# A ring of three PSUM slots for the hidden layer, and scaled copies of V made on GpSimd, in an attentional factorization machine

### Which function is being tuned?

```python
F, K, H, VOCAB = 32, 64, 64, 12500            # x is (32, 2048), all float32
V = emb_v[x]                                  # (32, 2048, 64)
iu, ju = np.triu_indices(F, k=1)              # 496 pairs
VV = V[iu] * V[ju]
hid = relu(einsum('pbk,kh->pbh', VV, at_w) + at_b)
score = einsum('pbh,ho->pbo', hid, at_h)
pooled = sum(VV * score, axis=0)
logit = pooled @ p + w0 + sum(w1[x], axis=0)
return sigmoid(logit)
```

### What does the change do?

- `Z` has three PSUM slots instead of two. The turn of the next fill has no PSUM tile of its own: it takes a slot of this ring before round 8, and round 10 waits for ScalarE's copy of it.
- The turn is made of 32 matmuls of 64x64 with a piece of the identity instead of 8 transposes of 128x128.
- The sums over p are 64 matmuls of 128x32 at the end of the fill before, instead of 32 of 128x64 spread over four visits. They go to the PSUM tile that later takes the scores (`SG`, one for each parity), so VectorE masks them before the scores begin, and the scores need no clearing matmuls.
- `pV` is made by GpSimd with two multiplications ahead of the fill's gathers, instead of by ScalarE with four activations.
- A step of products is two instructions of 128x(up to 1,984) instead of four of half that size; `X` and `H` have four slots of double size; the steps run in plain order, and the scores are taken after rounds 3, 7, 11 and 15.
- One joined table of embeddings and `w1` is stored, in two halves that VectorE and ScalarE join before the first fill; before there were two tables, joined within the first fill. The first turn waits for all 16 gathers, before for 8.

```diff
-SCORED_AFTER = {7: (0, 1), 9: (2, 3), 15: (4, 5)}
-GRAMS_AFTER = (3, 5, 11, 13)
-X_SLOTS, Z_SLOTS, H_SLOTS = 8, 2, 8
+TURN_BEFORE = 8
+SCORED_AFTER = {3: (-1, (6, 7)), 7: (0, (0, 1)), 11: (0, (2, 3)), 15: (0, (4, 5))}
+X_SLOTS, H_SLOTS, Z_SLOTS = 4, 4, 3
...
-        S = ps("S", [128, GROUP, FIELDS])
-        G = ps("G", [128, GROUP, FIELDS])
-        TR = ps("TR", [128, 2, COLS])
+        SG = [ps(f"SG{i}", [128, GROUP, FIELDS]) for i in range(2)]
...
+            def keep_pv(t, parity):
+                pool.wait_ge(v_ready, t + 1)
+                pool.wait_ge(gram_ready, t)
+                pool.nop(nofuse=True)
+                for half in range(2):
+                    nc.gpsimd.tensor_scalar(pV[:, :, half, :, :], V[parity][:, :, :].rearrange("p b (i c) -> p b c i", c=2),
+                                            pmask[:, half:half + 1], None, ALU.mult).then_inc(pv_ready, 1)
             def refill(t, parity):
-                pool.wait_ge(rows_turned, 2 * (t - 1))
+                pool.wait_ge(rows_turned, t - 1)
+                keep_pv(t - 2, parity)
                 pool.wait_ge(w1_kept, 2 * (t - 3))
                 gather(t, parity, table)
...
-                for g in groups:
+                for g in range(2):
                     for m in range(FILL_M):
-                        last = nc.tensor.transpose(TR[:, g, 128 * m:128 * m + 128],
-                                                   embs[:, g * FILL_M + m, 1:1 + 2 * EMB], ident[:, :])
+                        at = 64 * (g * FILL_M + m)
+                        for lo in (0, 64):
+                            for half in range(2):
+                                last = nc.tensor.matmul(Z[64 * half:64 * half + 64, slot, lo // 64, at:at + 64],
+                                                        rows[parity][lo:lo + 64, g * FILL_M + m, half, EMB_AT:EMB_AT + EMB],
+                                                        ident[lo:lo + 64, lo:lo + 64], start=True, stop=True)
...
-                for b in range(at, at + GROUP // len(GRAMS_AFTER)):
+            def grams(t, parity):
+                pe.wait_ge(pv_ready, 2 * t + 2)
+                if not (isinstance(t, int) and t <= 1):
+                    pe.wait_ge(prod_ready, t - 1)
+                for b in range(GROUP):
                     for g in range(2):
-                        last = nc.tensor.matmul(G[64 * g:64 * g + 64, b, :],
-                                                pV[parity][:, g, b, :, :, :].rearrange("p h c i -> p (h c i)"),
-                                                V[parity][:, g, b, :], start=(b == 0), stop=(b == GROUP - 1),
-                                                skip_group_check=True)
+                        for half in range(2):
+                            at = 32 * (2 * g + half)
+                            last = nc.tensor.matmul(SG[parity][at:at + 32, b, :],
+                                                    pV[:, g * GROUP + b, half, :, :].rearrange("p c i -> p (c i)"),
+                                                    V[parity][:, g * GROUP + b, :], start=(b == 0), stop=(b == GROUP - 1),
+                                                    skip_group_check=True)
...
             def products(t, parity, first, last):
                 for r in range(ROUNDS):
+                    if r == TURN_BEFORE and not last:
+                        pe.wait_ge(hid_ready, ROUNDS * t + TURN_BEFORE - Z_SLOTS + 1)
+                        turn(t + 1, 1 - parity, TURN_SLOT)
+                    hidden(t, r, first, last)
                     if r in SCORED_AFTER:
-                        if r == min(SCORED_AFTER):
-                            clear_scores(t, first)
...
+                    if r == ROUNDS - 1 and not last:
+                        grams(t + 1, 1 - parity)
```

More of the change, by code:

```diff
@@ L40, with z_slot, z_before @@
 COLS = GROUP * FIELDS
-ORDER = [(s, g) for four in (0, 4) for g in range(2) for s in range(four, four + 4)]
-SCORED_AFTER = {7: (0, 1), 9: (2, 3), 15: (4, 5)}
-LAST_STEPS, LAST_AFTER = (6, 7), 1
-GRAMS_AFTER = (3, 5, 11, 13)
-BATCHES = 4
-X_SLOTS, Z_SLOTS, H_SLOTS = 8, 2, 8
+TURN_BEFORE = 8
+SCORED_AFTER = {3: (-1, (6, 7)), 7: (0, (0, 1)), 11: (0, (2, 3)), 15: (0, (4, 5))}
+LAST_STEPS = (6, 7)
+X_SLOTS, H_SLOTS, Z_SLOTS = 4, 4, 3
 ROW = EMB + 1
-EMB_AT, W1_AT = (1, 0), (0, EMB)
+W1_AT, EMB_AT = 0, 1
 TAB_ROWS = VOCAB // 128
 TAB_TAIL = VOCAB - 128 * TAB_ROWS
-JOINS = ((0, 48), (48, TAB_ROWS))
+HALF_ROWS = ((0, TAB_ROWS // 2), (TAB_ROWS // 2, TAB_ROWS))
 def segments(s):
     n = FIELDS - 1 - 2 * s
-    return [(s, FIELDS - n, n, 0), (STEPS * 2 - 1 - s, n, FIELDS - n, GROUP * n)]
+    return [(s, FIELDS - n, n, 0), (STEPS * 2 - 1 - s, n, FIELDS - n, 2 * GROUP * n)]
+def z_slot(r):
+    return (r if r < TURN_BEFORE else r + 1) % Z_SLOTS
+TURN_SLOT = TURN_BEFORE % Z_SLOTS
+FIRST_TURN_SLOT = 2
+def z_before(r):
+    if r == 2:
+        return -3
+    if r < 2:
+        return r - 2
+    return r - 2 if TURN_BEFORE <= r < TURN_BEFORE + 2 else r - 3
 def afm_kernel(nc, r_x, emb_v, at_w, at_b, at_h, p, w0, w1, out):
@@ L68, in afm_kernel @@
     AX = mybir.AxisListType
-    table = [nc.dram_tensor(f"table{half}", (VOCAB, ROW), fp32, kind="Internal").ap() for half in range(2)]
+    table = nc.dram_tensor("table", (VOCAB, ROW), fp32, kind="Internal").ap()
     ctx = ExitStack()
@@ L136, in afm_kernel @@
         idx_staged = sem("idx_staged")
-        raw_loaded = sem("raw_loaded")
+        raw_loaded = [sem(f"raw_loaded{k}") for k in range(2)]
         tail_loaded = sem("tail_loaded")
-        rows_joined = [sem(f"rows_joined{half}") for half in range(2)]
-        table_stored = [sem(f"table_stored{half}") for half in range(2)]
+        rows_joined = [sem(f"rows_joined{k}") for k in range(2)]
+        table_stored = sem("table_stored")
         small_loaded = sem("small_loaded")
@@ L149, in afm_kernel @@
         w1_first = sem("w1_first")
-        first_rows = [sem(f"first_rows{g}") for g in range(2)]
+        first_rows = sem("first_rows")
         second_rows = sem("second_rows")
@@ L203, in _ @@
[L203 to L213, removed]
+            main = 128 * TAB_ROWS
@@ new lines, in _ @@
+            sp.dma_start(tail[:, W1_AT:W1_AT + 1], w1[main:VOCAB, :]).then_inc(tail_loaded, 16)
+            sp.wait_ge(tail_loaded, 32)
+            sp.dma_start(table[main:VOCAB, :], tail[:, :]).then_inc(table_stored, 16)
+            for k, (r0, r1) in enumerate(HALF_ROWS):
+                sp.wait_ge(rows_joined[k], 2)
+                sp.dma_start(table[0:main, :].rearrange("(p r) k -> p (r k)", p=128)[:, r0 * ROW:r1 * ROW],
+                             joined[:, r0:r1, :].rearrange("p r k -> p (r k)")).then_inc(table_stored, 16)
@@ L239, in gather @@
                             joint = source is table
[L240 to L244, removed]
+                            c0 = W1_AT if joint else EMB_AT
+                            arrived = rows_gathered[parity] if joint else (first_rows, second_rows)[t]
+                            pool.indirect_dma_start(out=rows[parity][:, g * FILL_M + m, half, c0:ROW], out_offset=None,
+                                                    in_=source, in_offset=at).then_inc(arrived, 16)
             def gather_w1(t):
@@ L263, in _ @@
             gather(1, 1, emb_v)
+            pool.wait_ge(rows_turned, 1)
+            pool.wait_ge(table_stored, 16 * 3)
+            gather(2, 0, table)
             pool.wait_ge(rows_turned, 2)
[L265 to L268, removed]
+            keep_pv(1, 1)
             gather(3, 1, table)
@@ L317, in _ @@
             last.then_inc(consts_ready, 1)
[L318 to L336, removed]
@@ new lines, in _, with mask_gram @@
+            dve.wait_ge(mask_chain, 5)
+            for half in range(2):
+                rng = slice(64 * half, 64 * half + 64)
+                last = nc.vector.tensor_copy(pmask[rng, half:half + 1], pcol[rng, :])
+            last.then_inc(pmask_ready, 1)
+            def mask_gram(t, parity):
+                dve.wait_ge(gram_ready, t + 1)
+                shape = [128, GROUP, FIELDS - 1]
+                nc.vector.tensor_tensor(gram[parity][:, :, 1:FIELDS], SG[parity][:, :, 1:FIELDS],
+                                        upper[:, 1:FIELDS].unsqueeze(1).to_broadcast(shape), ALU.mult
+                                        ).then_inc(gram_masked, 1)
@@ new lines, in weigh, with sum_pairs @@
+            def weigh(t, parity):
+                dve.wait_ge(gram_masked, t + 1)
+                dve.wait_ge(scored, STEPS * (t + 1))
+                nc.vector.tensor_tensor(prod[:, :, 1:FIELDS], SG[parity][:, :, 1:FIELDS], gram[parity][:, :, 1:FIELDS],
+                                        ALU.mult).then_inc(prod_ready, 1)
+            def sum_pairs(t):
+                dve.wait_ge(prod_ready, t + 1)
+                nc.vector.tensor_reduce(part[:, bass.ds(t * GROUP, GROUP)], prod[:, :, 1:FIELDS], AX.X, ALU.add
+                                        ).then_inc(part_ready, 1)
```

(118 more changed lines are left out.)

150 lines of the change are left out of this document (57 added, 93 removed).

### What does the profiler show before the change?

The page is one execution under the profiler, slowest core; times in us unless marked ns, Lnnn a source line. Parts: engine busy times, 40 slices in busy tenths (PEclk is TensorE's granted clock), DMA queues, the critical chain, the costliest instruction groups (busy, mean ns, idle before and its releaser), DMA issues.

```text
span 1396.6 us, 27050 instructions
## 1 busy us (share of the span) xinstructions
PE 1177.7 (84%) x10676; PEld 416.6 (30%) x10676; DVE 711.0 (51%) x1179; ACT 679.6 (49%) x771; POOL 556.2 (40%) x584
## 2 busy tenths in 40 slices
PE   1574899988889888888999988899888989997298
PEld 0222333332333322233333323333333333331033
DVE  4424565445466445556654555565455556533174
ACT  0432556444456554455654444565444556641175
POOL 6263433334443334444333344433334443337500
PEclk9686888788888888888888888898888898876599
DMA  7821111111111111111111111111111111111000
GB/s 117 170 51 13 17 11 11 11 13 15 15 14 11 11 11 14 15 15 13 11 13 11 13 15 15 14 10 12 11 14 15 15 14 11 12 11 15 0 0 2
DMA packets 19638, 27.35 MB, mean 20 GB/s; under 512 B 10646, under 2 KB 10662, under 8 KB 18982
## 3 DMA queue, kind: packets, MB, share of 16 engines
q0 software_dynamic: 17408, 17.07, 16.5%
q1 hardware_dynamic: 2214, 10.06, 1.8%
HBM read 20.59 MB, written 6.51 MB: 19 GB/s over the span
## 4 chain that ended last, share of the span: by engine, by line
PE 83%; issue 14%; another core or an unknown queue 1%; ACT 1%; SPq 0%; DMA 0%; DVE 0%; DVEq 0%; ACTq 0%
PE Z L478 50%; PE S L499 22%; PE G L517 6%; PE TR L457 4%; PE S L487 1%; ACT joined L394 0%; PE TR L558 0%; ACT H L426 0%; ACT pV L386 0%; DMA w_sb<-in_L_rec_at_w_dram 0%; SPq L188 0%; SPq L194 0%; SPq L193 0%; SPq L192 0%
## 5 line engine op out<-in xcount | busy, mean ns | idle before, releaser
L426 ACT ACTIVATE H<-Z,bias 128x1024 f32<-128x1024 f32 x512 | 550.9, 1114 | 667.9 <-remote 372.3
L357 DVE TENSOR_TENSOR X<-V 128x992 f32<-128x992 f32 (+15 forms) x1024 | 640.7, 694 | 448.3 <-PE Z L478 256.1
L478 PE MATMUL Z<-X,w_sb 64*64 64x512 f32 x4096 | 726.0, 648 | 71.1 <-issue 66.9
L242 POOL DMA_INDIRECT rows<-table,idx_stage x480 | 486.6, 1014 | 167.4 <-issue 144.8
L499 PE MATMUL S<-H,score_w 128*32 128x400 f32 (+15 forms) x4096 | 317.0, 429 | 57.5 <-issue 57.0
L478 PEld LDWEIGHTS Z<-X,w_sb 64*64 64x64 f32 x4096 | 164.9, 137 | 402.4 <-issue 395.4
L230 POOL COPY idx_stage<-idx 128x16 uint32 (+1 forms) x32 | 6.7, 210 | 569.9 <-ACT w_all L402 538.5
L499 PEld LDWEIGHTS S<-H,score_w 128*32 128x32 f32 x4096 | 132.7, 121 | 302.3 <-issue 249.1
L332 DVE TENSOR_TENSOR prod<-S,gram 128x512 f32<-128x512 f32 x32 | 22.1, 692 | 212.5 <-PE S L499 172.8
L457 PE MATMUL TR<-ident,rows 128*128 128x128 f32 x256 | 64.7, 377 | 58.0 <-issue 57.2
L517 PEld LDWEIGHTS G<-V,pV 128*64 128x64 f32 x2048 | 73.2, 139 | 134.3 <-issue 134.3
(11 more groups left out here) (38 smaller groups left out, 41.0 us busy)
## 6 DMA issues: line engine op xcount, KB each, us to landing
rows<-table,idx_stage POOLq DMA_INDIRECT x480
table<-joined SPq DMA_DIRECT2D x2, 1592.5 KB
table<-joined SPq DMA_DIRECT2D x2, 1560.0 KB
raw<-in_L_rec_emb_v_dram SPq DMA_DIRECT2D x1, 3104.0 KB
rows<-in_L_rec_emb_v_dram,idx_stage POOLq DMA_INDIRECT x32
w_all<-in_L_rec_w_dram,idx POOLq DMA_INDIRECT x32
idx_raw<-in_r_x_dram SPq DMA_DIRECT2D x4, 64.0 KB, 2.0
raw_w<-in_L_rec_w_dram SPq DMA_DIRECT2D x1, 48.5 KB
```

What stands on the lines that cost most here:

```text
L242: pool.indirect_dma_start(out=rows[parity][:, g * FILL_M + m, half, c0:c1], out_offset=None, in_=source[half] if joint else source, in_off ...
L357: last_one = nc.vector.tensor_tensor(xo, vj, vi.unsqueeze(3).to_broadcast(shape), ALU.mult)
L426: nc.scalar.activation(H[:, r % H_SLOTS, :, :], Z[:, r % Z_SLOTS, :, :], ACT.Relu, bias=bias[:, 0:1]).then_inc(hid_ready, 1)
L478: last = nc.tensor.matmul(Z[64 * par:64 * par + 64, r % Z_SLOTS, half, :], w_sb[k, :], X[k, r % X_SLOTS, par, :], start=True, stop=True)
```

### How long did it take before?

| | |
|---|---|
| median of 3 runs | 1388.72 us (1384.35 to 1391.8) |
| the profiled execution | 1398.52 us, span 1396.6 us |
| mean granted clock of TensorE | 0.829 of full speed |
| TensorE busy | 1177.7 us (84%), 10,676 matmul records |
| VectorE busy | 711.0 us (51%) |
| ScalarE busy | 679.6 us (49%) |
| GpSimd busy | 556.2 us (40%) |
| idle TensorE time put down to "issue" | 66.9 us before `Z`, 57.2 before `TR`, 57.0 before `S`, 18.6 before `G` |

### Faster or slower?

The kernel now needs 1.5% more time.

The changed kernel takes 1412.46 us (median of 10 runs, 1408.19 to 1427.76) against 1395.19 us for the kernel before (10 runs, 1384.35 to 1403.42): a ratio of 1.0148, 95% interval 1.0108 to 1.0189. It is slower, as forecast, but by 17 us and not by 126. The profiled execution took 1417.3 us with a span of 1415.1 us, 18.5 us above the one before.

What follows compares the result with a forecast made beforehand. The prediction took TensorE's stream, starved beside GpSimd's gathers, to bound the kernel. It summed 1389 + 115 (sums and turn) + 30 (crawl) - 15 (start) = 1519 us and forecast 1515 us, range 1410 to 1600.

Steps and rivals of the forecast that it cites:

- direction: Whole kernel: slower by over 0.5% at chance 0.79, within 0.5% 0.05, faster by over 0.5% 0.16.
- 115 us of new work on TensorE: Sums over p and turn, less the clearing of the scores: plus 3.8 us a fill over 30 fills.
- What bounds the kernel: Fill loop: TensorE's stream, starved beside 21 us of gathers, sets the time; PSUM slots, ScalarE and VectorE do not there.
- the sums grow from 2.6 to 5.3 us; 64 turn records at that pace are 2.6 us: TensorE in each fill: sums go from 64 to 128 records, turn from 8 to 64, at 16 records in 0.66 us.
- The rival that it named: Sums and turns on TensorE run four at once, cost no more; start's 15 us and shorter crawl left: 1355 us; no own chance.
- The gathers now start earlier, so that the crawl falls on the tiny sums: Gather half of a fill: crawl hits tiny sums rather than wide products, as long a record; 1 us a fill, 30 us.
- The start gains 15 us: Kernel start: one table stored instead of two, first sums no longer wait in mid-fill; 15 us off.

### Why was the prediction right in direction and wrong in size?

The prediction was 1515 us, 126 us above the kernel before; measured were 1412, 17 above. It summed 115 us of new work on TensorE, 30 us because the slow stretch beside the gathers would fall on tiny records, and 15 us off for the start (this sum gives 1519). The slow stretch, or crawl, is the part of a fill beside its 16 gathers in which TensorE starts at most 5 matmul records a microsecond.

- **What bounds the kernel: right.** TensorE is held up while GpSimd gathers. With 2 gathers a fill instead of 16, the other rows left as they were, a fill fell from 40.8 to 26.8 us in the kernel before and from 42.2 to 28.6 us in the changed one (one run each).
- **The failed step: "the sums grow from 2.6 to 5.3 us; 64 turn records at that pace are 2.6 us".** A record was priced at the pace of 128x64 weights, 16 in 0.66 us. The changed kernel's timeline has 64 records of the turn in 1.16 us and the 128 of the sums in 1.54 us. With the clearing gone (0.4 us) TensorE's own work in a fill falls by 1.4 us where the prediction added 3.8, the 115 us of its sum. Smaller weights made each record cheaper, and a count of records was no price.
- **The rival that it named, small sums and turns that cost no more and so 1355 us, had this price right and the time wrong.** Less busy time on TensorE did not shorten the fill.
- **"The gathers now start earlier, so that the crawl falls on the tiny sums": wrong for this kernel.** GpSimd's copies take 6.2 us ahead of the gathers, and in nearly all fills the sums pass in 1.3 to 2.7 us, before the crawl. With the copies moved to ScalarE the sums did crawl, at about 0.7 us for one to six records, and the kernel took 1587 us, 1.11 of before. The prediction had described that kernel and not this one; that its 30 us are near the 35 us that 13 passes of the loop lost is luck.
- **"The start gains 15 us": not there.** The first loop pass ends within 1 us of the same time in both kernels; what the change gains outside the repeated passes, 15.8 us, lies in the last pass and behind the loop.
- **Why it is slower at all, the main cause: the sums as 64 small matmuls instead of 32 wide ones.** With that alone taken back, the changed kernel took 1329 us, 0.936 of the kernel before, run beside it (0.952 of the 1395 us that it took beside the changed kernel); fetches of instructions, priced below, went with it. Put alone into the kernel before, small sums cost 1.044. They lengthen the slow stretch (from 16.5 to 19.6 us a fill in the kernel before, and 19.1 us in the changed kernel against 15.7 with wide sums), although TensorE is busy with them for less time. What is seen is that TensorE gets through less wide work beside the gathers: from the first gather of a fill to the end of the last it starts 95 records of the layer, the scores and their clearing in the kernel before and 86 with small sums put in, 86 in the changed kernel and 130 with wide sums. The sum had no term for this, so the direction was right partly by luck.
- **The strongest rival: the fetches of instructions.** The longer loop (1,875 instructions against 1,403) is fetched anew, 9.0 packets of 16 KB a pass, and none before. Where there are such packets, TensorE stands still at the end of each pass, 4.2 us on average in the changed kernel and none in the kernel before; most of this falls into time that is slow anyway. Taking the fetches away with the sums left small, by a turn of 4 matmuls instead of 32 that leaves out seven of eight tiles, gave 1.006 instead of 1.015 and a fill 1.1 us shorter, in a trace 16 us faster than the median; bringing them back under wide sums, with filler that takes 1.81 us a fill, made a fill 2.2 us longer. So they cost some 0.4 to 1.1 us of the 3.2 us between small and wide sums, and the shape of the sums is the larger part. The Trainium skill, "Runtime: NRT & Kernel Launch", section "Instruction fetch mechanics", gives TensorE's store as 2,048 instructions, refilled in blocks of 256 at a cost that is mostly hidden. Beside 16 gathers the net cost is small here, but with 2 gathers a fill the gaps at the passes' ends were 59 us in 13 passes, in the open; and a loop of 1,875 instructions, less than that store, was fetched anew, where one of 1,651 was not.
- **Another rival: TensorE's clock.** It does not fit as the cause: put into the kernel before, small sums made a fill 2.0 us longer with less of it at the granted clock of 0.50, 11.3 instead of 13.1 us. In the changed kernel wide sums do bring that part down, from 13.5 to 8.9 us a fill; how much of their gain this is was not separated.
- **Open:** why small sums leave less wide work beside the gathers, and what decides when the crawl begins. TensorE passed about 113 records after the first gather in the kernel before, 164 in the changed one, and with wide sums 96 to 180 in 21 of 26 fills and about 300 in five; neither a time nor a number of records fits all. Nor was it tried whether the third PSUM slot, the plain order of the steps or the single table bring the gain that is left with wide sums.

### What carries over to other kernels?

While an engine is held up in starting its instructions, price work in what it lets through before and during that stretch, and not in busy time: in the kernel before, small sums were busy for 0.8 us a fill less (4 x 0.46 against 4 x 0.66 us) and cost 4% of the time. Where a slow stretch is started by another engine, find out which instruction of your own stands there when it begins: 6 us of GpSimd's work ahead of the gathers was worth 8 to 12% of the time, and where the sums were small its removal put the crawl onto 128 tiny records. And when one change alters both the shape of the work and the number of instructions in a loop, take each back alone: here the shape was worth 5 to 7% of the time, and the fetches about 1%.

### What did the runs show of the hardware?

- While the indirect gathers run, the starts of instructions on TensorE fall into a raster of about 0.7 us once it has slowed down, on the first turn of the changed kernel as well, where nothing is looped yet:

```profile
39.68 0.36 PE L475 MATMUL Z<-ident,rows 64*64 64x64 f32 x1 [0.34 <-issue]
40.39 0.34 PE L475 MATMUL Z<-ident,rows 64*64 64x64 f32 x1 [0.35 <-issue]
41.08 0.36 PE L475 MATMUL Z<-ident,rows 64*64 64x64 f32 x1 [0.34 <-issue]
```

- VectorE shows the same raster beside the gathers at the start, with copies that take 0.15 us:

```profile
20.71 0.15 DVE L331 COPY score_w<-hcol 64x1 f32<-64x1 f32 x1 [0.43 <-issue]
21.40 0.15 DVE L331 COPY score_w<-hcol 64x1 f32<-64x1 f32 x1 [0.54 <-issue]
22.11 0.15 DVE L331 COPY score_w<-hcol 64x1 f32<-64x1 f32 x1 [0.56 <-issue]
```

- In the kernel before no instruction packet lands in the loop, and the crawl is there all the same; so it is not the packets.
- TensorE loops of 1,403 to 1,659 instructions got no instruction packet while they ran, loops of 1,875 got 9.0 of 16 KB a pass, and with these a gap of 3.4 to 4.6 us on average at the end of each pass.
- A copy scaled by p takes 3.2 us on GpSimd and 1.2 us on ScalarE for the same 128x1024 elements. The Trainium skill, "SBUF — State Buffer", section "Who interferes with whom", says that a VectorE operation with two SBUF inputs contends with a GpSimd operation that reads SBUF. VectorE's pair products ran beside the copies on GpSimd, but no run here separates such contention from GpSimd's own pace.
